# Attention with score units of three PSUM banks in two slots, and outputs one group behind

### Which function is being tuned?

```python
h = tokens(x)                                   # (8, 3138, 128)
qkv = layernorm(h) @ Wqkv.T + bqkv              # 8 heads of 16
q, k = rope(q), rope(k)
attn = softmax(einsum('bhqd,bhkd->bhqk', q, k) * SCALE)
h = h + (einsum('bhqk,bhkd->bhqd', attn, v) -> (b, n, c)) @ Wproj.T + bproj
scores = softmax(mean(layernorm(h), axis=1) @ Wg + bg)    # per image
h = h + gate * (layernorm(h) @ We[argmax] + be[argmax])
```

### What does the change do?

A unit is three banks (1,512 columns) in place of two. There are two score slots in place of three, so six banks of PSUM hold scores as before, and the ring is four units in place of six, 6,048 columns as before. A head has 52 units in place of 78, still in 26 groups of 3,024 columns. The strips of a group are those that end within its own units; before they ended one unit later. ScalarE waits on `used` ahead of every unit; before it did so for every third. The third bank of a unit has no partner within its unit, and the rows that a bank uses follow its number in the head. The exponential of the gate's logits comes ahead of unit 9 of 52; before it came ahead of unit 13 of 78.

```diff
--- before.py
+++ after.py
@@ -48,10 +48,11 @@
 HALF = 1570
 STRIPS = 2 * NT
 BW = 504
-UW = 2 * BW
+BANKS = 3
+UW = BANKS * BW
 UPH = -(-STRIPS * HALF // UW)
-SLOTS = 3
-RING = 6
+SLOTS = 2
+RING = 4
 EW = RING * UW
 GPH = UPH // SLOTS
 UPI = UPH * HEADS
@@ -59,7 +60,7 @@
 J_WIDTHS = [JW, JW, JW, HALF - 3 * JW]
 OW = 2 * JW
 OLOADS = 8
-assert UPH % RING == 0 and 2 * HALF >= N and STRIPS * HALF > (UPH - 1) * UW + BW
+assert UPH % RING == 0 and 2 * HALF >= N and STRIPS * HALF > UPH * UW - BW
 
 
 def strips_done(columns):
@@ -72,7 +73,7 @@
 
 
 
-GROUP_STRIPS = [range(strips_done(SLOTS * UW * i + UW) if i else 0, strips_done(SLOTS * UW * (i + 1) + UW))
+GROUP_STRIPS = [range(strips_done(SLOTS * UW * i), strips_done(SLOTS * UW * (i + 1)))
                 for i in range(GPH)]
 SECOND = next(i for i in range(GPH) if NT in GROUP_STRIPS[i])
 assert GROUP_STRIPS[SECOND][0] == NT and GROUP_STRIPS[-1][-1] == STRIPS - 1
@@ -93,7 +94,7 @@
         6: dict(zip(SLOT_GROUPS[:1] + SLOT_GROUPS[3:], range(6, 2 * NG))),
         7: dict(zip(SLOT_GROUPS[:1] + SLOT_GROUPS[2:], range(2 * NG, NCP)))}
 MAXIMA_AT = (5, 2)
-LOGITS_AT = 13
+LOGITS_AT = 9
 
 
 def bank_of(group):
@@ -235,7 +236,7 @@
         VX = [sb(f"VX{i}", [P, NT, 2 * HD]) for i in range(2)]
         E = sb("E", [P, EW])
         OB = sb("OB", [P, JW])
-        S = [ctx.enter_context(nc.psum_tensor(f"S{i}", [P, 2, 512], F32)) for i in range(SLOTS)]
+        S = [ctx.enter_context(nc.psum_tensor(f"S{i}", [P, BANKS, 512], F32)) for i in range(SLOTS)]
         PO = [ctx.enter_context(nc.psum_tensor(f"PO{i}", [P, 512], F32)) for i in range(2)]
 
 
@@ -510,11 +511,11 @@
             def exp_unit(g, u):
 
                 act.wait_ge(scores, UPH * g + u + 2)
-                if u % SLOTS == 2:
-
-                    i = u // SLOTS - 1
-                    done = strips_begun(SLOTS * UW * i) if i >= 0 else strips_begun(SLOTS * UW * (GPH - 1)) - STRIPS
-                    act.wait_ge(used, STRIPS * g + done + 2 * STRIPS)
+                if u < RING:
+                    done = strips_begun((UPH + u - RING + 1) * UW) - STRIPS
+                else:
+                    done = strips_begun((u - RING + 1) * UW)
+                act.wait_ge(used, STRIPS * g + done + 2 * STRIPS)
                 at = u % RING * UW
                 nc.scalar.activation(E[:, at:at + UW].rearrange("p (n w) -> p n w", w=BW),
                                      S[u % SLOTS][:, :, 0:BW], ACT.Exp, scale=SCALE).then_inc(probs, 1)
@@ -923,10 +924,11 @@
                     pe.wait_ge(qk_in[par], 16 * LOADS * (HEADS // 2 * b + h // 2 + 1))
                 if wait:
 
-                    pe.wait_ge(probs, UPI * b + UPH * h + u - 2)
-                left, right = ([(n, *piece) for piece in pieces(2 * u + n)] for n in range(2))
-                for n, k, q, at, w in filter(None, chain.from_iterable(zip_longest(left, right))):
-                    kt, rows_, q0 = k % NT, slice(TILE * n, TILE * n + KS), k // NT * HALF + q
+                    pe.wait_ge(probs, UPI * b + UPH * h + u - SLOTS + 1)
+                first, second, third = ([(n, *piece) for piece in pieces(BANKS * u + n)] for n in range(BANKS))
+                for n, k, q, at, w in filter(None, chain(chain.from_iterable(zip_longest(first, second)), third)):
+                    base = (BANKS * u + n) % 2 * TILE
+                    kt, rows_, q0 = k % NT, slice(base, base + KS), k // NT * HALF + q
                     r = rows_of(kt)
                     last = nc.tensor.matmul(S[u % SLOTS][0:r, n, at:at + w],
                                             KA[par][rows_, kt * P:kt * P + r].bitcast(F32R),
```

### What did one profiled run look like?

The page is one execution under the profiler, slowest core; times in us unless marked ns, Lnnn a source line. Parts: engine busy times, 40 slices in busy tenths (PEclk is TensorE's granted clock), DMA queues, the critical chain, the costliest instruction groups (busy, mean ns, idle before and its releaser), DMA issues.

```text
span 5361.3 us, 117031 instructions
## 1 busy us (share of the span) xinstructions
PE 4789.7 (89%) x42756; PEld 2345.9 (44%) x42756; DVE 1300.6 (24%) x2985; ACT 4602.3 (86%) x5018; POOL 42.5 (1%) x76
## 2 busy tenths in 40 slices
PE   3799899989899899998999989999889989899894
PEld 2344344434444444444444444444444434444442
DVE  6104001332113221152212411123211322001025
ACT  0789899989899898998989988899889989799892
POOL 0000000000000000000000000000000000000000
PEclk7899999999999999999999999999999999899996
DMA  3523432352343432343342442433332351332312
GB/s 105 94 38 71 75 44 54 59 118 33 58 70 69 88 51 51 59 82 74 52 69 51 77 90 37 77 58 100 50 57 52 59 118 27 57 58 36 63 28 63
DMA packets 107739, 344.68 MB, mean 64 GB/s; under 512 B 18637, under 2 KB 86680, under 8 KB 86680
## 3 DMA queue, kind: packets, MB, share of 16 engines
q1 hardware_dynamic: 107184, 336.81, 34.9%
HBM read 218.87 MB, written 117.87 MB: 63 GB/s over the span
## 4 chain that ended last, share of the span: by engine, by line
PE 64%; ACT 19%; issue 9%; DMA 3%; DVE 3%; SPq 1%; ACTq 1%; DVEq 0%
PE PO L954 30%; PE S L931 26%; ACT E L519 19%; PE PO L852 2%; DMA BS<-in_b_expert 2%; PE PO L845 1%; PE PO L890 1%; PE PO L840 1%; PE PO L869 1%; PE PO L843 1%; PE PO L876 1%; DVE DX L693 0%; DMA QA<-shift_scratch 0%; ACTq L517 0%; DMA qk_scratch<-PARTS 0%
## 5 line engine op out<-in xcount | busy, mean ns | idle before, releaser
L519 ACT ACTIVATE E<-S 128x1008 f32<-128x1008 f32 x4992 | 4596.2, 1043 | 647.5 <-PE S L931 599.9
L954 PE MATMUL PO<-E,VX 128*32 128x393 f32 (+4 forms) x27136 | 2542.3, 492 | 23.8 <-ACT E L519 13.7
L931 PE MATMUL S<-QA,KA 50*128 50x504 f32 (+28 forms) x13120 | 2013.5, 394 | 342.1 <-issue 148.6
L931 PEld LDWEIGHTS S<-QA,KA 50*128 50x128 f32 x13120 | 1248.2, 188 | 1290.8 <-ACT E L519 826.4
L954 PEld LDWEIGHTS PO<-E,VX 128*32 128x32 f32 x27136 | 773.9, 110 | 1113.6 <-issue 531.9
L755 DVE COPY OB<-PO 128x393 f32<-128x393 f32 x128 | 72.8, 569 | 1369.3 <-PE PO L954 1369.3
L852 PE MATMUL PO<-XNT,WQK 128*128 128x224 f32 x448 | 149.9, 425 | 37.5 <-DVE QB L643 36.9
L643 DVE TENSOR_SCALAR QB<-PO,BQK 128x448 f32<-128x448 f32 (+1 forms) x112 | 76.7, 685 | 355.4 <-PE PO L852 345.9
L693 DVE RECIPROCAL DX<-DX 128x3138 f32<-128x3138 f32 x8 | 158.1, 19765 | 15.0 <-DMA DX<-o_scratch 15.0
L716 DVE TENSOR_TENSOR VRES<-PO,H 128x512 f32<-128x512 f32 (+1 forms) x56 | 35.4, 632 | 479.7 <-PE PO L869 479.7
L852 PEld LDWEIGHTS PO<-XNT,WQK 128*128 128x128 f32 x448 | 73.3, 201 | 143.9 <-issue 96.7
(11 more groups left out here) (80 smaller groups left out, 1167.5 us busy)
## 6 DMA issues: line engine op xcount, KB each, us to landing
QA<-qk_scratch SPq DMA_DIRECT2D x384, 196.1 KB
KA<-qk_scratch SPq DMA_DIRECT2D x384, 196.1 KB
qk_scratch<-PARTS SPq DMA_DIRECT2D x32, 1569.0 KB, 7.0
o_scratch<-OB SPq DMA_DIRECT2D x128, 196.5 KB, 1.9
h_scratch<-H SPq DMA_DIRECT2D x8, 1600.0 KB, 5.3
v_scratch<-VRES SPq DMA_DIRECT2D x8, 1600.0 KB, 5.2
VH<-v_scratch SPq DMA_DIRECT2D x64, 200.0 KB, 17.9
H<-h_scratch SPq DMA_DIRECT2D x8, 1600.0 KB, 15.4
```

Of the source, the lines that this page charges most:

```text
L519: nc.scalar.activation(E[:, at:at + UW].rearrange("p (n w) -> p n w", w=BW), S[u % SLOTS][:, :, 0:BW], ACT.Exp, scale=SCALE).then_inc(prob ...
L931: last = nc.tensor.matmul(S[u % SLOTS][0:r, n, at:at + w], KA[par][rows_, kt * P:kt * P + r].bitcast(F32R), QA[par][rows_, q0:q0 + w].bitc ...
L954: last = nc.tensor.matmul(PO[half][32 * j:32 * j + 32, to:to + c1 - c0], VX[par][0:r, kt, :], E[0:r, c0 % EW:c0 % EW + c1 - c0], start=kt ...
```

### What were the times without the change?

| | before |
|---|---|
| median of three runs | 5363.62 us |
| profiled execution | 5363.15 us, span 5361.3 us |
| mean granted TensorE clock | 0.945 |
| TensorE busy | 4789.7 us (89%) |
| ScalarE busy | 4602.3 us (86%) |
| VectorE busy | 1300.6 us (24%) |
| exponentials, line 519 | 4992 of 128 x 1008, 1043 ns each |
| score matmuls, line 931 | 13120 |
| output matmuls, line 954 | 27136 |

### What was expected?

Before, ScalarE bounds groups without side work (2.71 us) and TensorE those with it (2.99); the change adds a serial loop of 3.19 us. A mean loss of 0.32 us x 1,664 = +530 us gives 5,880 us, range 5,620 to 6,020.

### What happened to the run time?

Run time went up by 10.1%.

The changed kernel took 5896.0 us, median of 4 runs (5890.3 to 5917.8), against 5364.4 us for the kernel before (4 runs). The ratio is 1.1005, 95% interval 1.0977 to 1.1033: 532 us slower, or 0.32 us in each of 64 x 26 = 1,664 groups.

The account below looks back on a forecast made before the run.

Parts of the forecast that it names:

- A shorter ScalarE saves little: In each group, two exponentials take 2.65 us of ScalarE instead of 2.71, saving at most 100 us over 1,664 groups.
- The ring loop: In each group, three score banks, one output strip, signals and one exponential run in series through the four-unit ring: 3.19 us.
- signals: Signals within the series of scores, strip and exponential in each group, about 0.2 us.
- Third bank: Scores of a unit's third bank alone, 0.16 us or more after a pair of 0.51, about 0.67 us for three.
- Side work: Groups with side work lose about 0.34 us with small pieces (0.37 us) and 0.2 with large ones.
- The mean: Mean loss per group over all kinds of group, about 0.32 us, over 1,664 groups +530 us.
- The second loop: Through both score slots, in groups with side work: about 3.1 to 3.25 us per group.

### Why was the prediction right?

The forecast was 5,880 us in a range of 5,620 to 6,020, with a loop of scores, strip and exponential as the cause; the kernel took 5,896 us. The main cause is that loop: an exponential waits for a strip to let go of the ring, the strip stands behind the scores of the same unit, and these wait for an exponential. With the ring enlarged from four to six units and nothing moved in TensorE's program (the table of sines left out to make room), the loss fell from 532 to 239 us; with the same large ring and the outputs equally far behind, but two banks in three slots, it was gone (5358.3 against 5359.3 us). So about half of the loss, 293 us or 55%, went with the wait for the ring (up to 32 us of it, by an estimate from the granted clocks, can be a higher clock in that run), and the rest belongs to score units of three banks in two slots. The closeness of the total, 16 us, is luck: too large terms, a mean below what those terms give and a term left out cancelled.

- **A shorter ScalarE saves little.** Forecast: at most 100 us, because a column costs about 0.83 ns and only fixed cost goes. Two exponentials of 1,512 columns start 1.33 us apart when they follow each other, so a group needs about 2.66 us of ScalarE instead of 2.71. ScalarE waited more instead: its idle time before exponentials went from 647.5 to 1169.1 us.
- **The ring loop.** Forecast: three banks 0.67, strip 0.86, signals 0.2, exponential 1.46, together 3.19 us per group. Measured: 0.71, 0.86, 0.07 and 1.44, together 3.08 us. The step that was mis-sized is the signals. For a group without side work the loss is thus 0.37 us, not 0.48. ScalarE's waits for strips rose from 5.6 us (12 times) to 459.2 us (902 times).
- **Third bank.** It was put at 0.16 us or more after a pair of 0.51, as a sixth of the 0.90 us of six, which is 0.15; three banks took 0.71 to 0.72, so 0.21. In the Trainium skill, page "TensorE: Matmul & The Clock Gate", section "Part 3: Packing small matmuls — row/col tiling", small matmuls placed in different tiles of the array run at the same time. The trace agrees in part: in one run of six banks, where neighbours use different rows, a pair takes 0.90 / 3 = 0.30 us, less than twice the 0.21 us that a third bank without a partner adds.
- **Side work.** Forecast: a group's loss of 0.34 us with small pieces and 0.2 us with large ones. Compared group by group at full clock, the loss is about 0.2 us with pieces of 0.37 to 0.57 us and about 0.1 with pieces of 0.64 us, since TensorE binds there and keeps its six banks together. Both terms were too high.
- **The mean.** It was forecast at 0.32 us, but the forecast's own terms, weighted with the 852 groups without side work, 490 with smaller pieces and 294 with large ones, give 0.36 to 0.38 us, some 600 to 635 us in place of 530. Measured losses, weighted in the same way, give only about 0.27 us.
- **What the sum left out.** Once per head the first unit of a group waits for the late strip too, and the group is about 1.33 us longer: 64 x 1.33 = 85 us, or 0.05 us per group on average. With it the measured mean is 0.27 + 0.05 = 0.32 us, which is also 532 / 1,664.
- **The second loop.** Forecast only for groups with side work, 3.1 to 3.25 us. It runs from one unit's scores through both strips, the next unit's scores and two exponentials over two groups. It was seen in the chain only with the larger ring, at 2.88 us per group without side work and 3.06 with small pieces, where before has 2.71 and 2.86 (five groups from 1511.03 to 1525.35 us). This is what stayed of the loss. Whether the number of slots or the lone third bank makes it too long was not parted.
- **The granted clock is no main cause.** In the profiled executions its mean was 0.945 before and 0.941 after. Read as time at half speed, 2 x (1 - clock) x span, that is 590 and 698 us; of the 108 us more at most half, 54 us, could be lost. The other three executions after had 0.945 to 0.946, as before, and still took 5890 to 5899 us.

Reordering does not repair it. With the first strip put between the two units' scores the kernel took 5946 us: the wait was gone (12.1 us) but TensorE needed 2.90 us per group without side work and 3.52 with large pieces, because two strips take 1.46 us together and 0.80 each alone, and six banks 0.98 together and 0.65 for each three alone. With the first strip put ahead of both it took 6135 us, and with the outputs no longer behind 6163 us: each time exponential, strip and scores stood in series again, 3.13 and 3.11 us per group without side work. With the outputs no longer behind, side work is inside that loop: a group with a piece of 0.65 us takes 3.77 us (1074.58 to 1078.35 in its chain). With the first strip ahead it is not, but the mean granted clock was 0.905, and by the estimate of half speed up to 289 of the 771 us lost can be the clock's.

### What carries over to other kernels?

When slots become fewer and larger in the same memory, the total capacity stays but the engines' freedom shrinks: write down, for every wait of the consumer, which producer instruction releases it and what stands ahead of that instruction in the producer's program, and add up each circle of waits. Such a circle that is longer than either engine's own work sets the time; a few hundredths of a microsecond saved in fixed cost cannot pay for it. Work this out for every unit of a group and for the odd positions where borders of strips and units cross, not for the typical one alone, weigh each kind of group with its number, and split a run of like matmuls only if the time for the break is in the sum.

### What did the runs show that was not expected?

Breaking runs of matmuls costs TensorE time even when it never waits: in the kernel with the first strip between the scores, 0.46 us of 2.90 per group, against strips and banks in one run each.

After a short halt TensorE was slow for much longer than the halt lasted. In that same kernel it stood still from 713.72 to 716.43 us, 2.71 us, for a reason that the profile does not show, having run at a granted clock of 1.00. After it, the clock was at 0.50, the 1.2 GHz level, from 720 to 752 us, though TensorE was busy all the time. In the chain of waits a single strip took 1.46 us at 718.74 us, and 0.80 before the halt. The windows (stretch, length, then each engine's busy time, granted clock, DMA share, GB/s):

```profile
680.00:712.00 32.00, 31.48 (x265) 12.23 (x264) 0.57 (x1) 31.14 (x23) 0.00 (x0) 1.00 0.69 86
720.00:752.00 32.00, 32.00 (x157) 12.44 (x153) 0.57 (x1) 18.50 (x14) 0.00 (x0) 0.50 0.02 7
752.00:776.00 24.00, 24.00 (x207) 9.56 (x204) 0.00 (x0) 22.75 (x17) 0.00 (x0) 1.00 0.00 1
```

In 32 us at the low clock 14 exponentials were done, against 23 at the high one. That the halt made the clock fall, and what let it rise again at 752 us, was not tried. Every kernel here has such stretches, but not equally long: the mean granted clock was 0.945 before, 0.930 in this kernel and 0.905 with the first strip ahead of both units' scores, as an estimate 590, 835 and 1,167 us at half speed. A reordering thus changed the clock as well as the order, and its time has to be read with the clock beside it.
